# Moving the bias addition of an attention block from the feed-forward units into the attention slots on GpSimd

## The chip, the cores and the metric

The kernel runs on one core of one Trainium2 chip. The metric is the device time of one execution in microseconds. The five engines of the core are TensorE (PE in the profile, with its weight loads as PEld), VectorE (DVE), ScalarE (ACT), GpSimd (POOL) and SyncE (SP, which only issues transfers here).

## What is computed

Sixteen batches of 128 tokens with 512 features go through a cross-attention block (32 query heads in 8 groups, head width 16) and a gated feed-forward block in fp8, each with a layernorm ahead and a residual addition behind:

```python
def _L0_xattn_ref(q, k, v, Wq, Wk, Wv, Wfc, bfc):
    ...
    score = jnp.einsum('bhqd,bhkd->bhqk', qh, kh) / math.sqrt(HEAD_DIM)
    attn = jax.nn.softmax(score, axis=-1)
    out = jnp.einsum('bhqk,bhkd->bhqd', attn, vh)
    out = out.transpose(0, 2, 1, 3).reshape(N, S_, EMBED)
    return out @ Wfc.T + bfc
...
x = x + _L0_xattn_ref(_layernorm(x, axis=-1), ctx_2048, ctx_2048, L0_xattn_Wq, L0_xattn_Wk, L0_xattn_Wv, L0_xattn_Wfc, L0_xattn_bfc)
x = x + _L0_ffn_ref(_layernorm(x, axis=-1), L0_ffn_w_gating, L0_ffn_w_linear)
```

`bfc` is the vector of 512 biases of which the change speaks.

## The kernel before

Each engine has its own program, written out in order by hand; semaphores tie them together. The batches go in eight pairs (p = 0 to 7, pair p holds batches 2p and 2p + 1), and q = p + 1 is the next pair, whose keys, values, queries and scores are prepared while pair p is worked on. For each pair every engine runs two loops.

The first is the **slots**, n = 0 to 19 (`SLOTS`). Sixteen of them (`TILES`, 8 groups for each of 2 batches) make one tile of transposed scores each: TensorE multiplies (`scores_t`, L557), ScalarE takes the exponential twice (`weights`, L838 into p and L841 into phi as fp16), GpSimd computes the rest plo = p - phi (`weights_lo`, L1277), and TensorE multiplies plo and phi with the values (`weigh_values`, L577 and L579) `LAG` = 3 slots later. "Plo tile n" below is the one of slot n. GpSimd also has in the slots: the layernorm's rstd for the next pair (`norm_rstd`, slot 0), two parts of the split of the values (`values_rest`, L1265, slot 5, called vrest; `values_low`, L1271, slot 7; in pair 0 a slot earlier) and in slot 8 `norm2_rstd` (L1256) for the second batch of the pair before. VectorE sums the heads (`sums`, L1081 and L1083), divides into `ao` (L1093), and in slot 8 does `residual` of that same batch and in slot 10 its `norm2_apply` (L1120), which waits for the rstd. TensorE's slots hold the down projection of earlier pairs (L668) and projections of the next pair as well. In the last pair there is no next one, and `turn_out` (L595, the transposition of `ao`) of batch 14 stands in slot 13.

The second loop is the **units**, k = 0 to 7 (`UNITS`): the up projections of the pair before (`up`, L649) on TensorE, gelu and copies on ScalarE, products and row maxima on VectorE. GpSimd has there the rstd of the pair's first batch (k = 1), and `context_lo` (L1261), plus `chunk_clamp` of weights (L1297) in pairs 0 and 1.

The bias is added to the tokens that wait in `xr`, by GpSimd, one instruction per batch of 128 x 512 numbers:

```python
def add_bias(q, i):
    x1 = xr[:, (NB * q + i) % RING, :]
    if q == 0 and i == 0:
        pool.wait_ge(b_in, 16)
    pool.wait_ge(xn_ok, NB * q + i + 1)
    pool.tensor_tensor(x1, x1, bias[:, :], ALU.add).then_inc(xb_ok, 1)
```

`xn_ok` says that layernorm has read the tokens (slot 2 of the pair before), and `residual` (L1107) waits for `xb_ok`: for the first batch of a pair in unit 1 of that pair, for the second in slot 8 of the next pair. The two additions of pair 0 are made ahead of the loops.

Of the kernel before, what the change touches and what calls it, by code (L numbers as in the profile page):

```python
# [20 lines left out]
NB = 2  # L21
TOK = NB * SEQ
NP = BATCHES // NB
# [52 lines left out]
S_EARLY = {True: {n: 1 for n in range(13, 20)}, False: {15: 1, 16: 1, 17: 1, 18: 2}}  # L76
M_EARLY = {True: {n: 1 for n in range(14, 20)}, False: {16: 1, 17: 1, 18: 1}}
EARLY_BANK = ("G1", "T0", "T1")
BIAS_UNIT = (0, 0)
S_NORM = 0  # L80
CTX_UNIT = (0, 1, UNITS - 3)
CHAIN_E = dict(turn=0, project=(4, 5, 6, 7), residual=8, rstd=8, norm=9, turn2=13)
# [18 lines left out]
def up_chain(p):  # L101
    return NB * p + (p == NP - 1)


def chains(p):

    got = ([(CHAIN_0, 0)] if p == 1 else []) + ([(CHAIN_E, NB * p - 1)] if p else [])
    return got + ([(CHAIN_LAST, BATCHES - 2)] if p == NP - 1 else [])
# [34 lines left out]
def xattn_ffn_kernel(nc, x_d, ctx_d, w_d, bfc_d, out_d):  # L143
    ctx = ExitStack()
    with ctx:
# [110 lines left out]
        def chunk_place(c):  # L256
            name = W_PLACE[c]
            if name[0] == "s":
                return stage[:, int(name[2]), :]
            if name[0] in "qlg":  # L260
                return {"q": raw, "l": raw_l, "g": raw_g}[name[0]][:, int(name[1]), :]
            r = int(name[1])
            return xr[:, r:r + 2, :].rearrange("p b n -> p (b n)")
# [7 lines left out]
        def chunk_in(c):  # L271
            return w_in[W_PLACE[c]], 16 * W_PLACE[:c + 1].count(W_PLACE[c])
# [975 lines left out]
        def _(pool):  # L1248
            def norm_rstd(q):
                pool.wait_ge(var1_ok, q + 1)  # L1250
                pool.tensor_tensor(rstd1[:, :], var1[:, :], half_neg[:, :], ALU.pow).then_inc(rstd1_ok, 1)

            def norm2_rstd(b):
                i = b % NB
                pool.wait_ge(var2_ok, b + 1)
                pool.tensor_tensor(rstd2[:, i:i + 1], var2[:, i:i + 1], half_neg[:, 0:1], ALU.pow).then_inc(rstd2_ok, 1)  # L1256

            def context_lo(q, h):
                rows = slice(2 * h, 2 * h + 2)
                pool.wait_ge(c_hi, 2 * q + h + 1)  # L1260
                pool.tensor_tensor(cx[:, 1, rows, :], cin[:, rows, :], cx[:, 0, rows, :].bitcast(F32), ALU.subtract).then_inc(c_lo, 1)  # L1261

            def values_rest(q):
                pool.wait_ge(v_hi, q + 1)
                pool.tensor_tensor(vrest[:, :, :].rearrange("p b (g d) -> p b g d", g=GROUPS),  # L1265
                                   vsum[:, :, :].rearrange("p b (g d) -> p b g d", g=GROUPS),
                                   vt[:, q % 2, :, :, 0:HD], ALU.subtract).then_inc(v_rest, 1)

            def values_low(q):
                pool.wait_ge(v_mid, q + 1)  # L1270
                pool.tensor_tensor(vt[:, q % 2, :, :, 2 * HD:3 * HD], vrest[:, :, :].rearrange("p b (g d) -> p b g d", g=GROUPS),  # L1271
                                   vt[:, q % 2, :, :, HD:2 * HD], ALU.subtract).then_inc(v_ok, 1)

            def weights_lo(p, n):
                e = TILES * p + n
                pool.wait_ge(phi_ok, e + 1)
                pool.tensor_tensor(plo[:, e % PBUF, :], p32[:, e % P32BUF, :], phi[:, e % PBUF, :],  # L1277
                                   ALU.subtract).then_inc(plo_ok, 1)
# [7 lines that stand above are left out]
# [9 lines left out]
            def chunk_clamp(c):  # L1295
                pool.wait_ge(*chunk_in(c))
                pool.tensor_scalar(chunk_place(c), chunk_place(c), FP8_MAX, -FP8_MAX, ALU.min, ALU.max).then_inc(w_clamp, 1)  # L1297
# [30 lines left out]
            for p in range(NP):  # L1328
                first, last, q = p == 0, p == NP - 1, p + 1
                for n in range(SLOTS):  # L1330
                    if n < TILES:
                        weights_lo(p, n)
                    if q < NP:
                        if n == S_NORM:
                            norm_rstd(q)
                        if n == S_V[first][1] + 2:
                            values_rest(q)
                        if n == S_V[first][1] + 4:
                            values_low(q)
                    if p < 2 and n in CLAMP_SLOTS[p]:  # L1340
                        chunk_clamp(clamped.pop(0))
                    for chain, b in chains(p):
                        if n == chain["rstd"]:
                            norm2_rstd(b)
                for k in range(UNITS):
                    if not first and k == 1 + last:
                        norm2_rstd(up_chain(p))
                    if p < 2 and k in CLAMPS_UP[p]:
                        chunk_clamp(clamped.pop(0))
                    for i in range(NB):  # L1350
                        if q < NP and k == BIAS_UNIT[i]:
                            add_bias(q, i)
                    if q + 1 < NP and 0 <= k - CTX_UNIT[min(p, 2)] < 2:
                        context_lo(q + 1, k - CTX_UNIT[min(p, 2)])

# [33 lines left out]
```

## Time and profile before

| | |
|---|---|
| median of 3 runs | 454.75 us (453.87 to 456.79) |
| the profiled execution | 456.79 us, of which the span from the first to the last instruction is 454.8 us |
| TensorE busy | 424.9 us (93%) |
| VectorE busy | 330.5 us (73%) |
| ScalarE busy | 313.8 us (69%) |
| GpSimd busy | 239.8 us (53%), 228 instructions |
| mean granted TensorE clock | 0.966 of full speed |

Busy time is the sum of an engine's instructions; a stretch in which an engine is busy can still be one in which it holds nobody up. The middle pairs (2 to 6) repeat at a distance of 50.4 us.

### The profile page before, as it was taken

The page shows a single profiled execution, that of the slowest core. Times are in us where ns is not written, and L with a number is a line of the kernel's source. Part 1 is how long each engine was busy: PE and PEld are TensorE (multiplying, and loading weights), DVE is VectorE, ACT ScalarE, POOL GpSimd, SP SyncE. Part 2 cuts the span into 40 slices and gives each one's busy share as a digit, 9 for nine tenths or more (in the row PEclk, how much of TensorE's full clock was granted, in tenths as well). Part 3 has the DMA queues.
Part 4 walks back from the last instruction along what each step waited for, and adds up shares of the span by engine and source line. Part 5 has one row for each costly group of instructions (what it writes and reads, how often), then busy time and mean ns, then how long its engine had stood idle before and what let it go on. Part 6 is the DMA issues. An engine that isn't in the chain of part 4 may idle for free.

```text
span 454.8 us, 9696 instructions
## 1 busy us (share of the span) xinstructions
PE 424.9 (93%) x3596; PEld 329.1 (72%) x3596; DVE 330.5 (73%) x687; ACT 313.8 (69%) x576; POOL 239.8 (53%) x228
## 2 busy tenths in 40 slices
PE   6887889799899999999999999999999998999997
PEld 6755756577677778787877778787877785568783
DVE  4776578888987589767897689758987676666351
ACT  6845958685798747974697748974698647865450
POOL 5575996694639702883168603983178502950000
PEclk9966958899999999999999999999999999999999
DMA  8894598286503370145303460236203330000001
GB/s 277 305 251 163 146 340 234 66 303 143 188 1 89 94 190 4 43 123 117 95 5 95 114 163 1 67 101 156 56 20 100 76 88 3 25 25 1 2 25 69
DMA packets 21231, 49.66 MB, mean 109 GB/s; under 512 B 4672, under 2 KB 5184, under 8 KB 21184
## 3 DMA queue, kind: packets, MB, share of 16 engines
q1 hardware_dynamic: 20828, 48.22, 37.2%
q10 hardware_dynamic: 356, 0.82, 0.6%
q8 instruction: 29, 0.48, 0.5%
q14 instruction: 18, 0.15, 0.1%
HBM read 23.86 MB, written 4.19 MB: 62 GB/s over the span
## 4 chain that ended last, share of the span: by engine, by line
PE 69%; DVE 15%; POOL 6%; ACT 4%; issue 3%; DMA 2%; ACTq 1%; POOLq 0%; DVEq 0%
PE bank L649 21%; PE bank L668 11%; PE bank L451 7%; PE bank L452 6%; PE bank L453 6%; PE bank L557 5%; DVE mneg L1070 4%; POOL plo L1277 4%; PE bank L528 4%; PE bank L486 2%; PE bank L577 2%; PE bank L579 2%; DMA qs<-cq 2%; DVE osum L1083 2%; PE bank L497 1%
## 5 line engine op out<-in xcount | busy, mean ns | idle before, releaser
L1277 POOL TENSOR_TENSOR plo<-p,phi 128x512 f16<-128x512 f32 x128 | 152.6, 1204 | 70.3 <-ACT phi L841 69.5
L649 PE MATMUL bank<-x2T,wgate 128*128 128x256 fp8e4 x1024 | 125.1, 273 | 0.0
L649 PEld LDWEIGHTS bank<-x2T,wgate 128*128 128x128 fp8e4 x1024 | 94.7, 98 | 22.0 <-issue 5.6
L1070 DVE TENSOR_REDUCE mneg<-bank 128x4 fp32r<-128x512 f32 x128 | 84.5, 684 | 16.1 <-PE bank L528 15.9
L838 ACT ACTIVATE p<-bank 128x512 f32<-128x512 f32 x128 | 77.6, 606 | 21.2 <-PE bank L557 20.3
L841 ACT ACTIVATE phi<-bank 128x512 f16<-128x512 f32 x128 | 77.5, 605 | 0.0
L864 ACT CAST ff<-bank 128x512 bf16<-128x512 f32 x64 | 37.5, 585 | 46.0 <-PE bank L649 46.0
L528 PE MATMUL bank<-kmask,cq 128*128 128x512 f32 x128 | 60.1, 495 | 4.6 <-DVE mneg L1070 3.0
L668 PE MATMUL bank<-wlin,act 128*128 128x512 fp8e4 x224 | 64.3, 378 | 0.0
L557 PE MATMUL bank<-qs,ks 98*128 98x512 f32 x128 | 55.3, 432 | 4.5 <-ACT phi L841 2.4
L860 ACT ACTIVATE gate<-bank 128x512 bf16<-128x512 f32 x64 | 38.2, 597 | 26.0 <-PE bank L649 25.9
L577 PEld LDWEIGHTS bank<-vt,plo 128*128 128x128 f16 x512 | 32.1, 98 | 28.9 <-issue 19.1
L577 PE MATMUL bank<-vt,plo 128*128 128x49 bf16 x512 | 45.9, 190 | 2.1 <-POOL plo L1277 1.2
L579 PE MATMUL bank<-vt,phi 128*128 128x49 bf16 x512 | 43.9, 186 | 0.0
L451 PE MATMUL bank<-cx,wq 128*128 128x256 f32 x112 | 39.8, 356 | 0.8 <-DVE cx L1002 0.8
L1126 DVE TENSOR_TENSOR prod<-gate,ff 128x512 bf16<-128x512 bf16 x64 | 30.2, 472 | 13.1 <-ACT ff L864 13.1
L1261 POOL TENSOR_TENSOR cx<-cin,cx 128x512 fp32r<-128x512 f32 x14 | 18.1, 1296 | 38.6 <-ACT cx L788 38.6
L1256 POOL TENSOR_TENSOR rstd<-var,half_neg 128x1 f32<-128x1 f32 x16 | 9.1, 569 | 55.3 <-DVE var L1113 55.3
L1083 DVE TENSOR_REDUCE osum<-bank 128x128 f32<-128x384 f32 x64 | 35.7, 557 | 2.2
L451 PE MATMUL bank<-wfc,aoT 128*128 128x512 f32 x64 | 31.5, 493 | 3.8 <-DVE aoT L1002 3.7
L579 PEld LDWEIGHTS bank<-vt,phi 128*128 128x128 f16 x512 | 33.4, 98 | 0.0
L528 PEld LDWEIGHTS bank<-kmask,cq 128*128 128x128 f32 x128 | 25.1, 201 | 10.3 <-DVE mneg L1070 6.6
(117 smaller groups left out, 823.1 us busy)
## 6 DMA issues: line engine op xcount, KB each, us to landing
qs<-cq SPq DMA_DIRECT2D x90, 128.0 KB, 2.4
stage<-in_w SPq DMA_DIRECT2D x15, 512.0 KB, 6.7
ks<-khl SPq DMA_DIRECT2D x96, 64.0 KB, 2.0
cin<-in_ctx SPq DMA_DIRECT2D x8, 512.0 KB, 4.1
xr<-in_x SPq DMA_DIRECT2D x16, 256.0 KB, 3.2
out<-xr SPq DMA_DIRECT2D x16, 256.0 KB, 2.5
raw_l<-in_w SPq DMA_DIRECT2D x4, 512.0 KB, 8.9
raw_g<-in_w SPq DMA_DIRECT2D x4, 512.0 KB, 9.6
```

Of the source, the lines that this page charges most:

```text
L451: pe.matmul(out, a[1], b[0], start=first, stop=False)
L528: pe.matmul(bank_of("S", q, i, s)[:, :], cq[:, 0, j, tok(i)], kmask[:, 2 * half:2 * half + 2, :, tok(i)], start=True, stop=True).then_inc( ...
L557: pe.matmul(T[n % 2][:, :], ks[rows, p % 2, g // 2, g % 2, tok(i)], qs[rows, g // 2, :, tok(i)], start=True, stop=True).then_inc(st_done, 1)
L577: pe.matmul(out, plo[:, (TILES * p + n) % PBUF, j * SEQ:(j + 1) * SEQ], vt[:, p % 2, i, g, :], start=True, stop=False)
L579: mm = pe.matmul(out, phi[:, (TILES * p + n) % PBUF, j * SEQ:(j + 1) * SEQ], vt[:, p % 2, i, g, :], start=False, stop=True)
L649: mm = pe.matmul(out[:, h * TOK:(h + 1) * TOK], wgate8[:, UH * v + h, kk, part, :], x2T[:, pair, kk, :], start=kk == 0, stop=kk == KT - 1)
L668: mm = pe.matmul(lin_bank(b)[:, :], act_tile(b // NB)[:, h, b % NB, :], wlin8[:, h, :], start=h == 0, stop=h == HT - 1)
L838: act.activation(p32[:, e % P32BUF, :], T[n % 2][:, :], ACT.Exp, scale=QUARTER).then_inc(p32_ok, 1)
L841: act.activation(phi[:, e % PBUF, :], T[n % 2][:, :], ACT.Exp, scale=QUARTER).then_inc(phi_ok, 1)
L1070: dve.tensor_reduce(dst[:, :, 2 * half:2 * half + 2, j].rearrange("p a r -> p r a"), bank_of("S", q, i, s)[:, :].rearrange("p (r a k) -> p ...
L1083: dve.tensor_reduce(osum[:, b, :].rearrange("p (h d) -> p h d", h=UHEADS), o[:, :, 0:VPARTS * HD].rearrange("p h (a d) -> p h d a", a=VPARTS),
L1277: pool.tensor_tensor(plo[:, e % PBUF, :], p32[:, e % P32BUF, :], phi[:, e % PBUF, :], ALU.subtract).then_inc(plo_ok, 1)
```

## The change

`BIAS_UNIT`, which put both additions for the next pair into unit 0, becomes `BIAS_SLOT`, which puts the additions of pair p itself into its slots 5 and 8, for p = 1 to 7. Fourteen instructions move; none is added or left out.

```diff
-BIAS_UNIT = (0, 0)
+BIAS_SLOT = (5, 8)
...
                     if p < 2 and n in CLAMP_SLOTS[p]:
                         chunk_clamp(clamped.pop(0))
+                    for i in range(NB):
+                        if p and n == BIAS_SLOT[i]:
+                            add_bias(p, i)
                     for chain, b in chains(p):
                         if n == chain["rstd"]:
                             norm2_rstd(b)
...
                     if p < 2 and k in CLAMPS_UP[p]:
                         chunk_clamp(clamped.pop(0))
-                    for i in range(NB):
-                        if q < NP and k == BIAS_UNIT[i]:
-                            add_bias(q, i)
```

On GpSimd, from slot 2 of pair 1 to its unit 1 (plo is L1277, vrest and vt the split of the values, the stage row a clamp of weights):

```order
 L1277 TENSOR_TENSOR plo<-p,phi 128x512 x4
 L1265 TENSOR_TENSOR vrest<-vsum,vt 128x256
+L1285 TENSOR_TENSOR xr<-xr,bias 128x512
 L1277 TENSOR_TENSOR plo<-p,phi 128x512 x2
 L1271 TENSOR_TENSOR vt<-vrest,vt 128x16x16
 L1277 TENSOR_TENSOR plo<-p,phi 128x512
+L1285 TENSOR_TENSOR xr<-xr,bias 128x512
 L1256 TENSOR_TENSOR rstd<-var,half_neg 128x1
 L1277 TENSOR_TENSOR plo<-p,phi 128x512 x7
 L1297 TENSOR_SCALAR stage<-stage 128x1024
-L1285 TENSOR_TENSOR xr<-xr,bias 128x512 x2
 L1256 TENSOR_TENSOR rstd<-var,half_neg 128x1
```

One addition now stands between vrest and plo tile 6, the other between plo tile 8 and the rstd; the two behind tile 15 are gone. The middle pairs read the same but for the clamp.

On GpSimd, from the units of pair 6 (first two rows) through the slots of pair 7:

```order
-L1285 TENSOR_TENSOR xr<-xr,bias 128x512 x2
 L1256 TENSOR_TENSOR rstd<-var,half_neg 128x1
-L1277 TENSOR_TENSOR plo<-p,phi 128x512 x9
+L1277 TENSOR_TENSOR plo<-p,phi 128x512 x6
+L1285 TENSOR_TENSOR xr<-xr,bias 128x512
+L1277 TENSOR_TENSOR plo<-p,phi 128x512 x3
+L1285 TENSOR_TENSOR xr<-xr,bias 128x512
 L1256 TENSOR_TENSOR rstd<-var,half_neg 128x1
 L1277 TENSOR_TENSOR plo<-p,phi 128x512 x7
```

In the last pair, which has no vrest and vt, the additions stand behind plo tile 5 and behind plo tile 8, ahead of the rstd. The orders of the other engines are unchanged.

## Rows read from the trace of the kernel before

**Rows 1.** The page, chain that ended last, share of the span by engine.

```profile
PE 69%; DVE 15%; POOL 6%; ACT 4%; issue 3%; DMA 2%; ACTq 1%; POOLq 0%; DVEq 0%
```

**Rows 2.** The page, groups of instructions: busy, mean ns, idle before, releaser.

```profile
L1261 POOL TENSOR_TENSOR cx<-cin,cx 128x512 fp32r<-128x512 f32 x14 | 18.1, 1296 | 38.6 <-ACT cx L788 38.6
L1256 POOL TENSOR_TENSOR rstd<-var,half_neg 128x1 f32<-128x1 f32 x16 | 9.1, 569 | 55.3 <-DVE var L1113 55.3
```

**Rows 3.** Groups of GpSimd, the same columns.

```profile
L1285 POOL TENSOR_TENSOR xr<-xr,bias 128x512 f32<-128x512 f32 x16 | 20.1, 1277 | 4.6 <-DVE wq L1002 4.6
```

**Rows 4.** GpSimd in time, pair 3: start, us, what, idle before.

```profile
190.10 0.67 POOL L1265 TENSOR_TENSOR vrest<-vsum,vt 128x256 f32<-128x256 f32 x1
...
193.00 1.17 POOL L1277 TENSOR_TENSOR plo<-p,phi 128x512 f16<-128x512 f32 x1 [0.84 <-ACT phi L841]
...
194.75 1.18 POOL L1277 TENSOR_TENSOR plo<-p,phi 128x512 f16<-128x512 f32 x1
195.88 0.55 POOL L1256 TENSOR_TENSOR rstd<-var,half_neg 128x1 f32<-128x1 f32 x1
196.38 2.47 POOL L1277 TENSOR_TENSOR plo<-p,phi 128x512 f16<-128x512 f32 x2
...
206.83 2.51 POOL L1285 TENSOR_TENSOR xr<-xr,bias 128x512 f32<-128x512 f32 x2
217.09 0.54 POOL L1256 TENSOR_TENSOR rstd<-var,half_neg 128x1 f32<-128x1 f32 x1 [7.75 <-DVE var L1113]
```

**Rows 5.** TensorE in time, pair 3, slots 12 and 13.

```profile
199.28 0.20 PE L577 MATMUL bank<-vt,plo 128*128 128x49 bf16 x1
...
200.88 0.20 PE L577 MATMUL bank<-vt,plo 128*128 128x49 bf16 x1
```

**Rows 6.** VectorE in time, pair 3.

```profile
192.48 0.69 DVE L1142 TENSOR_TENSOR xr<-xr,bank 128x512 f32<-128x512 f32 x1
...
196.46 1.37 DVE L1120 TENSOR_SCALAR xn<-xr,mv,rstd 128x512 fp8e4<-128x512 f32 x1 [0.34 <-POOL rstd L1256]
...
198.58 0.29 DVE L1093 TENSOR_TENSOR ao<-osum,bank 128x128 f32<-128x128 f32 x1
...
207.95 0.68 DVE L1142 TENSOR_TENSOR xr<-xr,bank 128x512 f32<-128x512 f32 x1
```

**Rows 7.** GpSimd in time, pair 1, slot 5.

```profile
87.17 1.14 POOL L1265 TENSOR_TENSOR vrest<-vsum,vt 128x256 f32<-128x256 f32 x1
```

**Rows 8.** Chain of waits in time, pair 1, slots 7 to 18.

```profile
90.55 1.17 POOL plo L1277
...
92.35 1.12 POOL plo L1277
93.47 0.96 POOL rstd L1256
...
98.04 5.51 POOL plo L1277 x4
...
103.59 0.20 PE bank L577
```

**Rows 9.** GpSimd in time, pair 7, slot 6.

```profile
390.93 1.16 POOL L1277 TENSOR_TENSOR plo<-p,phi 128x512 f16<-128x512 f32 x1 [0.23 <-ACT phi L841]
```

**Rows 10.** Chain of waits in time, pair 7, slots 8 to 13.

```profile
395.24 0.51 POOL rstd L1256
...
395.77 1.37 DVE xn L1120
...
397.89 0.30 DVE ao L1093
...
398.33 0.63 PE bank L595 x4
```

**Rows 11.** TensorE in time, pair 7, slot 12.

```profile
396.92 0.20 PE L577 MATMUL bank<-vt,plo 128*128 128x49 bf16 x1 [0.19 <-POOL plo L1277]
```

**Rows 12.** Line 1120 on VectorE: duration ns min, median, max.

```profile
L1120 DVE TENSOR_SCALAR xn<-xr,mv,rstd x16: 546/1061/1378, 82.8 to 416.3; 128x512 fp8e4<-128x512 f32 x16
```

## The prediction

> **What bounds the kernel now.** I read the chain of waits first. TensorE carries 69% of it, VectorE 15%, GpSimd only 6% [rows 1]. So an instruction on GpSimd costs something only where GpSimd is on that chain or close behind it, and the whole question is where the two places of the bias addition lie against it. One pair of batches has 20 attention slots (the loop over n) and then 8 feed-forward units (the loop over k). For each pair I put GpSimd's instructions in order of time beside TensorE's and VectorE's. In the slots GpSimd makes one plo tile per slot and TensorE uses it three slots later. In the units it has almost nothing to do: the 16 small rstd instructions waited 55.3 us in all for VectorE, and the 14 context subtractions waited 38.6 us for ScalarE [rows 2].
>
> **What leaves.** Fourteen bias additions of 1.28 us mean (two of the sixteen, those of pair 0, stay where they are) [rows 3]. Issued one behind the other they take 1.25 us each: 2.51 us for two at 206.83, and then GpSimd stands idle for 7.75 us before the rstd at 217.09, which waits for VectorE's variance [rows 4]. Taking 2.5 us out ahead of an idle time of 7.75 us moves nothing on GpSimd. The other side is VectorE, which is on the chain just there. Its addition at L1142 took 0.68 us at 207.95, beside the bias on GpSimd, and 0.69 us at 192.48 without it [rows 6]. I find no slowdown to give back. The removal is worth 0, in each of the seven places. In the units of pair 0 the instruction behind the bias waits for ScalarE as well (it is one of the L1261 group [rows 2]), so 0 there too.
>
> **What is added, middle pairs (2 to 6).** I work in pair 3, slots from about 180 to 206 us; the five pairs repeat one pattern. The first addition comes behind vrest in slot 5. Vrest began at 190.10 and took 0.67 [rows 4]; the addition runs from 190.73 to 191.98. Plo tile 6 starts then, takes about 1.15 us like its neighbours, and is ready near 193.1. Tile 7 had started at 193.00 because it waited for ScalarE, so it starts at 193.10: of 1.25 us only 0.1 is left. TensorE wants tile 6 only three slots on. This one is covered by GpSimd's own idle time. The second addition is in slot 8, between tile 8 and the rstd. Tile 8 went from 194.75 to 195.9, rstd started at 195.88, tile 9 at 196.38 [rows 4]. All of these now come 1.25 + 0.1 = 1.35 us later: rstd at 197.23, tile 9 from 197.73 to about 198.9. The tiles behind it are late as well, by less and less, since GpSimd has idle time for some of them.
>
> Who waits? TensorE takes tile 9 at 199.28 [rows 5]. The tile lands near 198.9, some 0.35 us before that. That is the thinnest cover of the change. The second waiter is VectorE. Its normalisation at 196.46 waits for the rstd and moves 1.35 us to 197.8; it took 1.37 us, and behind it on VectorE stand the sums of heads, whose result (ao, 198.58 plus 0.29) TensorE needs for the product at 200.88 [rows 5, 6]. Ao moves from 198.87 to about 200.2, which is 0.6 us ahead of 200.88. So both waits end before TensorE asks. I take 0 for each of the five pairs; below nothing I exclude, for nothing leaves this stretch. If the cover is gone, the cost is what tile 9 is late beyond 0.35 us, five times.
>
> **Pair 1.** Here GpSimd is the chain. Vrest runs from 87.17 to 88.3 [rows 7], the first addition then ends at 89.55, tile 6 ends at 90.7, and tile 7, which began at 90.55, starts 0.1 us late [rows 7, 8]. Tile 8 follows at 92.45, then the second addition, then the rstd. The rows from 92.35 to 103.54 are GpSimd alone without any gap to speak of, tiles 9 to 15 included, and TensorE starts at 103.59 on the last tile [rows 8]. Nothing in that stretch can take in 1.25 us. I put +1.35 us on the path, with bounds of 1.0 (some of the later tiles had also been held by ScalarE or by a weight conversion of VectorE) and 1.8. After that the units of pair 1 begin with TensorE work at once, so the shift should stay; a part of these units is paced by VectorE and by weights coming in, and in the other bound all of it is swallowed there, 0.
>
> **Pair 7 (the last).** It has no keys, values or queries of a next pair to prepare, so slots are shorter and GpSimd has less idle time. After the first addition (tile 6, at 390.93, would move to about 391.9 [rows 9]), tiles 7 and 8 are at most 0.6 and 0.1 us late. Behind tile 8 the chain runs: rstd on GpSimd 395.24, normalisation on VectorE 395.77, sums, ao at 397.89, and TensorE's transposition of ao at 398.33 [rows 10]. The second addition is put into exactly this chain, ahead of the rstd: 1.25 us plus 0.1 left from the first. TensorE already waited 0.19 us for plo tile 9 at 396.92 [rows 11]; that tile is 1.35 us late too. Both routes give the same number, so +1.35 us. From 398.33 on, TensorE is nearly full to the end and everything in it is ordered behind that transposition. Bounds 0.9 and 1.6.
>
> **Sum.** 0 (removal) + 0 (five middle pairs) + 1.35 (pair 1) + 1.35 (pair 7) = +2.7 us. The profiled execution took 456.79 us, of which the span is 454.8; so it would become 459.5, +0.59%. It is the longest of the three runs; on their median of 454.75 the same 2.7 us give **457.4 us**.
>
> **A rule weighed.** VectorE's normalisation to fp8 took 546 ns at the least and 1378 ns at the most over 16 times [rows 12], and the long one of pair 3 began just behind a plo tile on GpSimd. The Trainium skill, page "SBUF — State Buffer", section "Who interferes with whom", says that VectorE's two-port modes and GpSimd share a port pair that one instruction holds to its end while the other stands still. The trace agrees: 1378 less 546 ns is 0.83 us, less than one plo tile. What it would do here is the second rival.
>
> **Rivals.** First, *swallowed*: the shift of pair 1, or of both pairs, is taken in later (in pair 1's units, where VectorE and the arriving weights set a part of the pace). Against it: no idle TensorE time of that size stands on the chain behind either place. It gives 454.75 to 456.1.
>
> Second, *a collision in the middle pairs* (slower than forecast and slower than before): the added instruction makes VectorE and GpSimd meet at new moments, and one of the two is held for up to 0.83 us, in the stretch from the second addition to tile 9. Point of decision: tile 9 later than the 0.35 us of cover. Price: (0.83 - 0.35) = 0.5 us in each of five pairs, 2.4 us on top, 459.8 in all. For it speaks the thin cover; against it, that while the second addition and the rstd run (195.98 to 197.73 by the steps above) VectorE has only work that reads PSUM, and waits for the rstd itself, so that normalisation and tile 9 meet as they did before. The page named above is its source as a rule; the 0.83 us is the trace's.
>
> Third, *a gain from the emptied turn*: if GpSimd's 2.5 us had been slowing VectorE's chain between slots and units, say by 0.5 us in each of seven turns, 3.5 us would come back and the result be 453.9. Against it stand the two equal L1142 rows [rows 6].
>
> **How the numbers follow.** A measurement of this kernel cannot tell apart less than about 1%, or 4.5 us. Chances: forecast 0.64, swallowed 0.18, collision 0.14, gain 0.04. The forecast's own bounds are 1.9 to 3.4 us of cost; with the runs' own spread (453.87 to 456.79) the range that leaves out no more than 2 in 10 goes from 454.4 (most of the swallowed case) to 460.2 (the collision). Over 1% slower means above 459.3: the collision and a tail of the forecast, 0.18. Over 1% faster means below 450.2, which only a larger gain than any row shows would give: 0.03. The rest, 0.79, is within 1%.
>
> **What the changed kernel's profile would show.** In pair 3 the rstd of slot 8 about 1.35 us later against the start of the slots, and no wait of TensorE at L577 for plo; the middle pairs no longer than they were. In pair 1 plo tile 15 ending about 1.35 us later, with TensorE's product behind it. In pair 7 the transposition of ao at 1.35 us later against the pair's start. In the turns GpSimd's idle time before the rstd grows from 7.75 to some 10 us. The prediction is wrong if the middle pairs grow, if the last pair has cover that I didn't see, or if the turns shrink.

## Result: slower by 4.5%, most of it in pairs whose normalisation waited for GpSimd

The changed kernel took 476.79 us (median of 4 runs, 473.19 to 478.74) against 455.77 us of the kernel before (453.87 to 457.62): a ratio of 1.0453, 95% interval 1.0367 to 1.0539. The forecast was 457.4 us with 460.2 as its upper end. Ratios are taken over the runs in the faster of the kernel's two states, so they need not equal the quotient of the medians given. The profiled execution took 473.64 us, its span 471.7 us. I compare it with the profiled execution of before, span 454.8; what follows accounts for these 16.9 us of span, while the medians of the timed runs lie 21.0 us apart.

The first reading is the length of each pair, from the start of its plo tile 0 to that of the next pair's (for pair 7 to the end). The third row is a second profile of the changed kernel, taken later as a control (e9 below).

| us | pair 0 | 1 | 2 | 3 | 4 | 5 | 6 | 7 |
|---|---|---|---|---|---|---|---|---|
| before | 43.70 | 55.73 | 50.36 | 50.38 | 50.37 | 50.39 | 50.36 | 71.20 |
| changed | 40.10 | 57.33 | 53.16 | 54.73 | 54.72 | 50.40 | 54.73 | 73.98 |
| changed, again | 42.30 | 59.04 | 50.36 | 50.39 | 54.58 | 54.58 | 54.61 | 72.51 |

The middle pairs are of two kinds. Some are as long as before to 0.02 us; the others are 4.2 to 4.4 us longer (one, pair 2 of the changed kernel, 2.8), and which ones they are differs from one execution to the next. Four of them make 15.9 us, where the whole span grew by 16.9; pair 1 gives 1.6 and pair 7 gives 2.8, while pair 0 was 3.6 us shorter. The change takes only the two additions out of its units; in other profiles with the same pair 0 (e9, e3 to e8, e11, e12) it took 40.42 to 45.14 us, so I don't put the 3.6 us down to the change.

The page of the changed kernel, the chain by engine and the groups of L1120 and L577:

```profile
PE 53%; DVE 18%; POOL 18%; ACT 4%; issue 3%; DMA 2%; POOLq 0%; DVEq 0%; ACTq 0%
...
L577 PE MATMUL bank<-vt,plo 128*128 128x49 bf16 x512 | 46.2, 190 | 14.6 <-DVE ao L1093 11.1
...
L1120 DVE TENSOR_SCALAR xn<-xr,mv,rstd 128x512 fp8e4<-128x512 f32 x16 | 29.5, 1846 | 15.9 <-POOL rstd L1256 15.9
```

TensorE's share of the chain fell from 69% [rows 1] to 53%, GpSimd's rose from 6% to 18%. The mean of the normalisation L1120 is 1846 ns over 16 instructions, and TensorE waited 11.1 us at L577 for VectorE's ao. The spread of that one instruction (duration in ns, least, median and most), of which before stands in [rows 12]:

```profile
L1120 DVE TENSOR_SCALAR xn<-xr,mv,rstd x16: 546/1313/4742, 79.9 to 433.1; 128x512 fp8e4<-128x512 f32 x16
```

Its work is the same, and its least and median are about what they were; its longest is 4742 ns instead of 1378. Here it is in pair 3. GpSimd in time in the changed kernel (start, us, instruction), against [rows 4]:

```profile
191.11 0.67 POOL L1265 TENSOR_TENSOR vrest<-vsum,vt 128x256 f32<-128x256 f32 x1
191.74 1.29 POOL L1285 TENSOR_TENSOR xr<-xr,bias 128x512 f32<-128x512 f32 x1
193.00 2.29 POOL L1277 TENSOR_TENSOR plo<-p,phi 128x512 f16<-128x512 f32 x2
...
195.89 1.16 POOL L1277 TENSOR_TENSOR plo<-p,phi 128x512 f16<-128x512 f32 x1
197.01 1.26 POOL L1285 TENSOR_TENSOR xr<-xr,bias 128x512 f32<-128x512 f32 x1
198.24 0.54 POOL L1256 TENSOR_TENSOR rstd<-var,half_neg 128x1 f32<-128x1 f32 x1
198.75 5.81 POOL L1277 TENSOR_TENSOR plo<-p,phi 128x512 f16<-128x512 f32 x5
209.41 1.17 POOL L1277 TENSOR_TENSOR plo<-p,phi 128x512 f16<-128x512 f32 x1 [4.85 <-ACT phi L841]
```

VectorE in the same stretch, against [rows 6]:

```profile
198.81 4.74 DVE L1120 TENSOR_SCALAR xn<-xr,mv,rstd 128x512 fp8e4<-128x512 f32 x1 [1.70 <-POOL rstd L1256]
203.47 0.20 DVE L1081 RECIPROCAL bank<-bank 128x8 f32<-128x8 f32 x1
203.71 0.56 DVE L1083 TENSOR_REDUCE osum<-bank 128x128 f32<-128x384 f32 x1
204.30 0.29 DVE L1093 TENSOR_TENSOR ao<-osum,bank 128x128 f32<-128x128 f32 x1
```

TensorE, the first product of plo tile 10 (slot 13), against the row 200.88 of [rows 5]:

```profile
204.65 0.20 PE L577 MATMUL bank<-vt,plo 128*128 128x49 bf16 x1 [2.62 <-DVE ao L1093]
```

The rstd began 198.24 - 191.11 = 7.13 us after vrest, before it was 5.78: 1.35 us later, as forecast. Tile 9 began right behind it, and the normalisation was issued at 198.81, 0.06 us after tile 9, just as before. But before it ran between tiles 9 and 10. Here tiles 9, 10, 11 and 12 went through one behind the other, at 1.12 us each, and it ended at 203.55. Below I call such a normalisation, of over 1.5 us, *held*. It came in at the handover from tile 12 to tile 13, though no idle time of GpSimd stands there. ScalarE's phi of tile 12 and of tile 13, and the plo tiles 11 and 13:

```profile
201.28 0.60 ACT L841 ACTIVATE phi<-bank 128x512 f16<-128x512 f32 x1
202.56 0.59 ACT L841 ACTIVATE phi<-bank 128x512 f16<-128x512 f32 x1
```

```profile
200.99 1.17 POOL L1277 TENSOR_TENSOR plo<-p,phi 128x512 f16<-128x512 f32 x1
203.22 1.34 POOL L1277 TENSOR_TENSOR plo<-p,phi 128x512 f16<-128x512 f32 x1
```

Tile 12 could start from 201.88 on, 0.28 us before tile 11 ended, and it went ahead of VectorE. Tile 13 could start from 203.15 on, only 0.12 us before tile 12 ended, and here VectorE got in; the record of tile 13 is 1.34 us long where its neighbours have 1.16. Behind the normalisation stood the sums and ao, and TensorE waited 2.62 us for ao. Then the clock: busy time, granted clock (1.00 is 2.4 GHz) and the rest by stretch,

```profile
195.00:199.00 4.00, 4.00 (x48) 3.20 (x47) 2.16 (x7) 2.80 (x7) 4.00 (x6) 1.00 0.45 109
199.00:204.50 5.50, 3.02 (x29) 2.25 (x24) 5.43 (x4) 3.62 (x7) 5.50 (x5) 1.00 0.46 160
204.50:208.50 4.00, 3.85 (x30) 3.00 (x31) 1.66 (x5) 0.79 (x2) 0.06 (x1) 0.57 0.00 0
```

TensorE was busy 3.02 of 5.5 us while it waited, and the granted clock of the stretch behind was 0.57, so for most of it the lower level of 1.2 GHz. The pair of L668 products there took 1.03 us, against 0.59 beside the same place at the full clock. The wait (2.62 us) and the slow stretch together are the 4.35 us of the pair. Pair 2 was held just as long (4.74 us) and its clock stayed at 1.00: it grew by 2.80 us. So the wait alone is worth 2.6 to 2.8 us and the slow stretch about 1.55. The page's row of the granted clock in 40 slices of 11.8 us shows the three slow stretches, in the slices of pairs 3, 4 and 6 (200, 259 and 366 us); before, that row has nothing but nines from the tenth slice on.

```profile
PEclk9979898899999999989999899999999899999999
```

In pair 5 of the same execution the normalisation came through after one tile, as before, and that pair cost nothing:

```profile
308.26 1.37 DVE L1120 TENSOR_SCALAR xn<-xr,mv,rstd 128x512 fp8e4<-128x512 f32 x1 [1.70 <-POOL rstd L1256]
```

In pair 7 the place of the second addition is seen as forecast, and something beside it. The chain in order of time:

```profile
409.69 1.16 POOL plo L1277
410.85 1.23 POOL xr L1285
412.07 0.52 POOL rstd L1256
412.62 1.37 DVE xn L1120
...
414.74 0.30 DVE ao L1093
...
415.17 0.63 PE bank L595 x4
```

```profile
395.00:399.00 4.00, 2.42 (x12) 0.92 (x10) 2.16 (x5) 3.97 (x9) 1.16 (x1) 1.00 0.00 0
399.00:402.80 3.80, 3.69 (x24) 2.32 (x25) 0.78 (x2) 3.35 (x8) 3.42 (x4) 0.55 0.02 5
```

From tile 8 to the transposition of ao it is 415.17 - 409.69 = 5.48 us; before it was 398.33 - 394.08 = 4.25, so 1.23 us more by the addition. Another 1.5 us was lost ahead of that, in slots 1 to 4, where the granted clock was 0.55 after a stretch in which TensorE was busy 2.42 of 4.00 us. In the same 4 us TensorE was busy 2.77 us before and 2.41 us in the second profile of the changed kernel, and the clock fell in neither. In that second profile pair 7 was 72.51, 1.31 us longer than before.

### The profile page after: what moved, and what is told of

Read it like the earlier page. It is cut to its first block, busy times and chain, and to the rows that moved or that the text cites. A ratio compares the mean times of both kernels' runs of the same rounds, so it can differ in the third digit from the quotient of the medians.

```text
span 471.7 us, 9696 instructions
## 1 busy us (share of the span) xinstructions
PE 427.8 (91%) x3596; PEld 330.7 (70%) x3596; DVE 345.2 (73%) x687; ACT 314.7 (67%) x576; POOL 239.3 (51%) x228
## 3 DMA queue, kind: packets, MB, share of 16 engines
HBM read 23.86 MB, written 4.19 MB: 59 GB/s over the span
## 4 chain that ended last, share of the span: by engine, by line
PE 53%; DVE 18%; POOL 18%; ACT 4%; issue 3%; DMA 2%; POOLq 0%; DVEq 0%; ACTq 0%
PE bank L649 20%; POOL plo L1277 12%; PE bank L668 7%; PE bank L451 5%; DVE xn L1120 5%; PE bank L452 4%; PE bank L453 4%; DVE mneg L1070 4%; PE bank L528 4%; PE bank L557 3%; POOL xr L1285 3%; DVE osum L1083 2%; DMA qs<-mrow 2%; PE bank L486 1%; ACT phi L841 1%
## 5 line engine op out<-in xcount | busy, mean ns | idle before, releaser
L1277 POOL TENSOR_TENSOR plo<-p,phi 128x512 f16<-128x512 f32 x128 | 152.0, 1207 | 71.0 <-ACT phi L841 70.5
L668 PE MATMUL bank<-wlin,act 128*128 128x512 fp8e4 x224 | 66.4, 389 | 0.0
L528 PE MATMUL bank<-kmask,cq 128*128 128x512 f32 x128 | 58.7, 481 | 5.3 <-DVE mneg L1070 3.5
L577 PEld LDWEIGHTS bank<-vt,plo 128*128 128x128 f16 x512 | 32.3, 98 | 42.6 <-issue 19.8
L557 PE MATMUL bank<-qs,ks 98*128 98x512 f32 x128 | 56.5, 441 | 4.7 <-ACT phi L841 2.4
L577 PE MATMUL bank<-vt,plo 128*128 128x49 bf16 x512 | 46.2, 190 | 14.6 <-DVE ao L1093 11.1
L451 PE MATMUL bank<-cx,wq 128*128 128x256 f32 x112 | 41.1, 367 | 1.6 <-DVE cx L1002 1.6
L1120 DVE TENSOR_SCALAR xn<-xr,mv,rstd 128x512 fp8e4<-128x512 f32 x16 | 29.5, 1846 | 15.9 <-POOL rstd L1256 15.9
L1126 DVE TENSOR_TENSOR prod<-gate,ff 128x512 bf16<-128x512 bf16 x64 | 31.2, 487 | 13.1 <-ACT ff L864 13.1
```

The costliest lines, as they stand in the source:

```text
L451: pe.matmul(out, a[1], b[0], start=first, stop=False)
L528: pe.matmul(bank_of("S", q, i, s)[:, :], cq[:, 0, j, tok(i)], kmask[:, 2 * half:2 * half + 2, :, tok(i)], start=True, stop=True).then_inc( ...
L557: pe.matmul(T[n % 2][:, :], ks[rows, p % 2, g // 2, g % 2, tok(i)], qs[rows, g // 2, :, tok(i)], start=True, stop=True).then_inc(st_done, 1)
L577: pe.matmul(out, plo[:, (TILES * p + n) % PBUF, j * SEQ:(j + 1) * SEQ], vt[:, p % 2, i, g, :], start=True, stop=False)
L668: mm = pe.matmul(lin_bank(b)[:, :], act_tile(b // NB)[:, h, b % NB, :], wlin8[:, h, :], start=h == 0, stop=h == HT - 1)
L1120: dve.tensor_scalar(xn2[:, :], xr[:, b % RING, :], mv2[:, i, 0:1], rstd2[:, i:i + 1], ALU.subtract, ALU.mult, saturate=False).then_inc(xn2 ...
```

## Experiments

Theory **S** was formed from the above: the normalisation is held off the port that VectorE and GpSimd share for as long as GpSimd has one instruction released behind the other. Against it stood **L**: the rstd is simply late, and late rstds make late pairs; and **C**: two more GpSimd instructions in the slots are too many, wherever they stand. Edits are against the changed kernel unless said.

**e1, only the slot 5 addition.**

```diff
-                    for i in range(NB):
-                        if p and n == BIAS_SLOT[i]:
-                            add_bias(p, i)
+                    if p and n == BIAS_SLOT[0]:
+                        add_bias(p, 0)
...
+                    if p and k == 0:
+                        add_bias(p, 1)
```

> Only the addition of a pair's first batch is in slot 5; the second stands in unit 0 of its own pair, so nothing stands between plo tile 8 and the rstd. Theory S (a starved VectorE: its normalisation, a two-port instruction, cannot start while GpSimd has one released instruction behind the other): the rstd is at most 0.1 us late, tile 10 is still released only just before tile 9 ends, the normalisation takes 1.37 us as before, middle pairs 50.4 us; pair 1 +1.3; span about 456.3. Rival L (plain lateness of the rstd by the addition): the same here, since the rstd is not late. Rival C (it is the number of additions in the slots that costs, by 2 us each): middle pairs 52.5, span about 464.

Measured: 456.21 us (8 runs), ratio 0.9977 (0.9931 to 1.0022) to the kernel before; span 457.3; middle pairs 50.37 to 50.39; pair 1 57.03, pair 7 71.69. One addition in slot 5 costs nothing that can be measured, so C is out. One normalisation (pair 5) took 2.50 us: it lost to tile 10 as well and came in ahead of tile 11, and the pair was 50.39 us long all the same. A hold by one more instruction is covered.

**e2, only the slot 8 addition.**

```diff
-                    for i in range(NB):
-                        if p and n == BIAS_SLOT[i]:
-                            add_bias(p, i)
+                    if p and n == BIAS_SLOT[1]:
+                        add_bias(p, 1)
...
+                    if q < NP and k == 0:
+                        add_bias(q, 0)
```

> Only the addition of the second batch is in slot 8, ahead of the rstd; the first is in unit 0 of the pair before. Theory S: normalisation 4.74 us in most middle pairs, these 53 to 54.7 us long; span 468 to 472. Rival L: 1.25 us late and no more, within the cover of TensorE, middle pairs 50.4, span about 457. Rival C: middle pairs 52.5, span about 463.

Measured: 456.97 us (8 runs), ratio 1.0022 (0.9975 to 1.0069); span 456.5; middle pairs 50.38 to 50.39; all their normalisations 1.37 or 1.38 us.

S missed here as I had put it, and L's 457 us and 50.4 us came out; L falls only with e3. The rstd was 1.25 us late and tiles 10 and 11 were released behind tile 9 as in the changed kernel (phi of tile 10 was ready 1.4 us before tile 9 ended, in the changed kernel 1.5), and nothing was held. So released work behind the normalisation isn't enough. Both additions are needed for the damage, each alone does none.

**e3, the addition behind the rstd.**

```diff
-                    for i in range(NB):
-                        if p and n == BIAS_SLOT[i]:
-                            add_bias(p, i)
+                    if p and n == BIAS_SLOT[0]:
+                        add_bias(p, 0)
                     for chain, b in chains(p):
                         if n == chain["rstd"]:
                             norm2_rstd(b)
+                    if p and n == BIAS_SLOT[1]:
+                        add_bias(p, 1)
```

> As the changed kernel, but in slot 8 the rstd goes first and the addition stands behind it, so the rstd is 0.1 us late instead of 1.35. Theory S: the normalisation meets the addition with plo tiles 9, 10 and 11 already released behind it; it takes 4 to 6 us in most middle pairs, these 52 to 55 us long; span 465 to 473. Rival L (the lateness of the rstd is what counts): normalisation at most 1.4 us, middle pairs 50.4, span about 457.

Measured: 467.16 us (2 runs), ratio 1.0233 (1.0128 to 1.0337), span 464.5. Pairs 2 to 4 took 50.4 us, pairs 5 and 6 took 54.7, and their normalisations 5.97 and 5.98 us. The longest one:

```profile
L1120 DVE TENSOR_SCALAR xn<-xr,mv,rstd x16: 546/1117/5977, 80.3 to 425.9; 128x512 fp8e4<-128x512 f32 x16
```

L falls: the rstd was on time and two pairs were late. The hold is longer by one instruction, the addition. S had expected it in most middle pairs; it came in two of five.

**e5, GpSimd waits for the normalisation.**

```diff
+                    if p and n == 9:
+                        pool.wait_ge(xn2_ok, NB * p)
                     if n < TILES:
                         weights_lo(p, n)
```

> The changed kernel with one wait more: GpSimd starts plo tile 9 only when the normalisation of slot 10 is done. The rstd is as late as in the changed kernel. Theory S: with GpSimd idle the normalisation takes 0.55 us, is done 0.6 us after the rstd, TensorE is not held in the middle pairs or by less than 0.3 us, these 50.4 to 50.7 us; pair 7 about 72.5, span 455.5 to 458. Rival L (late rstd makes a late pair, whatever the port does): middle pairs stay at 53 to 55 us, span 470 or more, since the wait only adds idle time on GpSimd.

Measured: 463.93 us (2 runs), ratio 1.0162 (1.0050 to 1.0274), span 463.0; middle pairs 50.73 to 50.78. VectorE in pair 3, GpSimd beside it, and TensorE's product of tile 9:

```profile
201.60 0.55 DVE L1120 TENSOR_SCALAR xn<-xr,mv,rstd 128x512 fp8e4<-128x512 f32 x1 [1.67 <-POOL rstd L1256]
```

```profile
201.03 0.53 POOL L1256 TENSOR_TENSOR rstd<-var,half_neg 128x1 f32<-128x1 f32 x1
202.23 4.53 POOL L1277 TENSOR_TENSOR plo<-p,phi 128x512 f16<-128x512 f32 x4 [0.66 <-DVE xn L1120]
```

```profile
203.45 0.20 PE L577 MATMUL bank<-vt,plo 128*128 128x49 bf16 x1 [0.20 <-POOL plo L1277]
```

With the same late rstd, but GpSimd idle, the normalisation took 0.55 us in every pair, and no pair was of the 54 us kind. What remains, 0.37 us a pair, is tile 9: 1.35 us late by the additions and 0.66 by the wait, 2.0 in all. The forecast gave it 0.35 us of cover beyond the 1.35, so 1.70 in all, and 2.0 less 1.70 is 0.3: the cover was read rightly. The span missed the expected 455.5 to 458 by pairs 1 (59.25) and 7 (74.13), where stretches at a granted clock of 0.57 to 0.83 stood that I had not counted.

**e4, slots 11 and 14.**

```diff
-BIAS_SLOT = (5, 8)
+BIAS_SLOT = (11, 14)
```

> The additions stand in slots 11 and 14, behind the normalisation of slot 10 instead of ahead of it. Theory S (starvation by released GpSimd work behind the rstd): up to tile 9 everything is as in the kernel before, so the normalisation takes 1.37 us in all middle pairs, these 50.4 us; pair 1, whose slots GpSimd bounds, +2 to +3; span 456 to 459. Rival C (two additions anywhere in the slots are too many for GpSimd): middle pairs 51.5 or more, span 461 or more.

Measured: span 455.9, middle pairs 50.37 to 50.41, all normalisations there 1.37 or 1.38 us, pair 1 57.42, pair 7 72.59. Pair 1 grew by 1.7 us where 2 to 3 were expected, and the span lies 0.1 below the range. The two timed runs were 457.88 and 467.30, too far apart for a verdict; the profile shows none of the long pairs. In the middle pairs two more instructions of GpSimd cost nothing here.

**e12, slots 11 and 14 again**, the same edit (it ran last).

> The kernel of e4 (additions in slots 11 and 14) once more, since one of its two runs took 467.30 us beside a profile with no held normalisation. Theory K (GpSimd's idle time ahead of tile 7 protects the normalisation of slot 10): no held normalisation in this profile either, and runs at 454 to 460 us, ratio 1.000 to 1.006 to the kernel before; the 467.30 was an outlier. Rival: the late additions make some other wait that comes and goes, and several runs are at 464 us or more.

Measured: 459.00 us (5 runs, 455.99 to 465.19) against 454.01 of before, ratio 1.0106 (1.0053 to 1.0159); the profiled execution was the longest, 465.19, span 463.2. Its middle pairs are 50.37 to 50.41 again and their normalisations 1.37 or 1.38 us, so the part that mattered held. But the kernel is about 1% slower than the one before, which neither expectation had: two runs are above 460, only one above 464. Pair 7 is 72.58, in e4 72.59, both at the full granted clock throughout: 1.4 us more than before. Pair 1 is 57.42 us in e4, at the full clock throughout, and 62.36 in e12, with stretches of 0.57 to 0.89; what makes the clock fall there in one execution and not in the next I did not settle. So slots 11 and 14 save the middle pairs and still pay in pairs 1 and 7, as the prediction reckoned for slots 5 and 8.

What then sets e2 and e4 apart from the changed kernel? GpSimd's gaps. In the kernel before and in e2, e4 and e12 GpSimd is idle for 0.84 us ahead of tile 7 [rows 4]. In the changed kernel, e1 and e3 the slot 5 addition fills that gap, and GpSimd runs without any from tile 1 to the normalisation, 14 us. This is theory **K**, and **Q** is its rival: only the number of tiles released behind the rstd counts. The next two separate them.

**e7, both additions in slot 8.**

```diff
-BIAS_SLOT = (5, 8)
+BIAS_SLOT = (8, 8)
```

> Both additions stand in slot 8 ahead of the rstd. GpSimd keeps its idle time ahead of plo tiles 6 and 7 and gets twice the backlog at tile 9; the rstd is 2.5 us late. Theory K (the normalisation loses the port only where GpSimd has run without a gap since slot 1; one idle time ahead of tile 7 prevents it): 1.37 us in all five middle pairs; only TensorE's cover is overdrawn, 51 to 51.5 us a pair, span 460 to 463. Theory Q (only the number of released tiles behind the rstd decides): held in most middle pairs, 4.7 us or more, these 55 to 57 us, span 475 or more.

Measured: 468.17 us (2 runs), ratio 1.0264 (1.0127 to 1.0401), span 464.2; middle pairs 51.18 to 51.21, all normalisations 1.37 us. GpSimd in pair 3:

```profile
194.81 1.17 POOL L1277 TENSOR_TENSOR plo<-p,phi 128x512 f16<-128x512 f32 x1 [0.84 <-ACT phi L841]
...
197.68 2.52 POOL L1285 TENSOR_TENSOR xr<-xr,bias 128x512 f32<-128x512 f32 x2
200.14 0.56 POOL L1256 TENSOR_TENSOR rstd<-var,half_neg 128x1 f32<-128x1 f32 x1
200.66 5.83 POOL L1277 TENSOR_TENSOR plo<-p,phi 128x512 f16<-128x512 f32 x5
```

**e8, a gap put into the changed kernel.**

```diff
+                    if p and n == 8:
+                        pool.wait_ge(phi_ok, TILES * p + 10)
                     if n < TILES:
                         weights_lo(p, n)
```

> The changed kernel, but plo tile 8 waits until ScalarE has made phi tile 9, which gives GpSimd an idle time of 0.9 us ahead of tile 8 and makes all behind it as much later, so that the backlog at tile 9 is larger than in the changed kernel. Theory K: the normalisation takes 1.37 us in all middle pairs; these 51 to 51.5 us (cover of tiles 8 and 9 overdrawn), span 459 to 463. Theory Q: held in most middle pairs as in the changed kernel or more, 54.7 us or more, span 472 or more.

Measured: 464.65 us (2 runs), ratio 1.0187 (1.0050 to 1.0324), span 464.7; middle pairs 51.03 to 51.05; all normalisations 1.37 us. GpSimd in pair 3:

```profile
195.78 2.32 POOL L1277 TENSOR_TENSOR plo<-p,phi 128x512 f16<-128x512 f32 x2
198.04 0.69 POOL L1271 TENSOR_TENSOR vt<-vrest,vt 128x256 bf16<-128x256 f32 x1
199.65 1.16 POOL L1277 TENSOR_TENSOR plo<-p,phi 128x512 f16<-128x512 f32 x1 [0.92 <-ACT phi L841]
200.77 1.28 POOL L1285 TENSOR_TENSOR xr<-xr,bias 128x512 f32<-128x512 f32 x1
202.01 0.55 POOL L1256 TENSOR_TENSOR rstd<-var,half_neg 128x1 f32<-128x1 f32 x1
202.52 5.82 POOL L1277 TENSOR_TENSOR plo<-p,phi 128x512 f16<-128x512 f32 x5
```

In the middle pairs both came out where K had put them and far from Q. The spans came out 1.2 us (e7) and 1.7 us (e8) above K's ranges, with pair 7 at 75.49 and 74.63 us and pair 1 at 59.09 in e7. In e8 everything of the changed kernel is there, later still by 0.9 us and with more tiles released (phi of tile 10 was ready 2.5 us before tile 9 ended). One idle time of 0.92 us four instructions ahead of the normalisation, and it was never held. Their own cost against before, 0.66 us (e8) and 0.82 us (e7) a pair, is the overdrawn cover: tile 9 ends 2.32 us (e8) and 2.48 us (e7) later in the pair than before, and less the 1.70 us of the forecast that is 0.62 and 0.78.

**e9, the changed kernel again**, without an edit.

> The changed kernel once more, as a control of how often it happens: theories S and K both expect the normalisation held for 4.74 us in some of the five middle pairs (four in the first profile), each such pair 4.35 us longer (the first of a row 2.8), the others 50.4 us, and a span of 471 to 477.

Measured: 476.58 us (2 runs), span 471.0. Held in pairs 4, 5 and 6 (4.73 us each), not in 2 and 3. The table above has the lengths. The first held pair of the row was 4.2 us longer, not the 2.8 that I expected from the first profile: here the slower clock followed it too.

**e11, the gap early.**

```diff
+                    if p and n == 3:
+                        pool.wait_ge(phi_ok, TILES * p + 5)
                     if n < TILES:
                         weights_lo(p, n)
```

> The changed kernel, but plo tile 3 waits until ScalarE has made phi tile 4: an idle time of GpSimd of about 1 us early in the slots, and none between tile 3 and the normalisation (12 instructions, 11 us). It asks how the run without a gap has to look. Theory K1 (one idle time anywhere after slot 1 is enough): 1.37 us in all five middle pairs, these 50.4 to 51.3 us, span 459 to 464. Theory K2 (what counts is that some 12 instructions stand without a gap ahead of it): held for 4.7 us in two or more middle pairs, these 54.5 us or more, span 467 or more.

Measured: one run, 479.61 us, beside one of before at 458.10; span 477.6. The gap was 0.97 us long, and from tile 3 to the normalisation there was no other:

```profile
194.20 3.40 POOL L1277 TENSOR_TENSOR plo<-p,phi 128x512 f16<-128x512 f32 x3 [0.97 <-ACT phi L841]
197.57 0.68 POOL L1265 TENSOR_TENSOR vrest<-vsum,vt 128x256 f32<-128x256 f32 x1
198.20 1.28 POOL L1285 TENSOR_TENSOR xr<-xr,bias 128x512 f32<-128x512 f32 x1
199.44 2.28 POOL L1277 TENSOR_TENSOR plo<-p,phi 128x512 f16<-128x512 f32 x2
201.68 0.67 POOL L1271 TENSOR_TENSOR vt<-vrest,vt 128x256 bf16<-128x256 f32 x1
202.31 1.16 POOL L1277 TENSOR_TENSOR plo<-p,phi 128x512 f16<-128x512 f32 x1
203.43 1.28 POOL L1285 TENSOR_TENSOR xr<-xr,bias 128x512 f32<-128x512 f32 x1
204.67 0.55 POOL L1256 TENSOR_TENSOR rstd<-var,half_neg 128x1 f32<-128x1 f32 x1
205.18 5.62 POOL L1277 TENSOR_TENSOR plo<-p,phi 128x512 f16<-128x512 f32 x5
```

```profile
L1120 DVE TENSOR_SCALAR xn<-xr,mv,rstd x16: 535/902/5832, 81.9 to 439.1; 128x512 fp8e4<-128x512 f32 x16
```

Held for 5.83 us in pairs 2, 3 and 4 (these 56.2 to 57.7 us), not in 5 and 6 (50.87). A gap somewhere is not enough; it has to be close ahead, which is what the expectation calls K2.

**e10, the kernel before with one wait in the last pair.** It was meant as a version that beats both.

```diff
+                    if last and n == 9:
+                        pool.wait_ge(xn2_ok, NB * p)
                     if n < TILES:
                         weights_lo(p, n)
```

> The kernel before with one wait more, in the last pair alone: GpSimd starts plo tile 9 of pair 7 only when the normalisation of slot 10 is done. The chain through the rstd and the normalisation carries that pair. Theory S: the normalisation finds the port free and takes 0.55 us instead of 1.37, the transposition of ao in slot 13 comes 0.8 us sooner, pair 7 takes about 70.4 us instead of 71.2; plo tile 9 is 0.6 us later and may take back a part through ScalarE. In the measured time this is 0.2%, less than its spread. Rival: tile 9's delay takes the gain's place, pair 7 71.2 to 71.8.

Measured: 454.90 us (12 runs), ratio 0.9994 (0.9971 to 1.0018). The normalisation of pair 7 did take 0.56 us, but from it to the first up projection behind the slots it was 406.87 - 396.43 = 10.44 us, before 406.07 - 395.77 = 10.30: tile 9's delay took the gain's place. Pair 7 itself was 72.87, because its first slots fell into a stretch of granted clock 0.71. No version tried beats the kernel before.

Counted over the middle pairs of all profiles in which GpSimd is busy behind the rstd: where GpSimd had an idle time ahead of tile 6, 7 or 8 (before, e2, e4, e7, e8, e10, e12), 35 of 35 normalisations took 1.37 or 1.38 us. Where it had none from tile 3 or earlier to the normalisation (changed, e9, e1, e3, e11), 13 of 25 were held longer, 12 of them by four or five instructions and one (e1) by two. Two things limit this count. In 20 of the 35 (before, e4, e10, e12) phi of tile 10 was ready only 0.18 to 0.22 us before tile 9 ended, so little stood released behind the normalisation; the gap alone is tested by the 15 of e2, e7 and e8. And the pairs of one execution need not be independent of each other: held ones stand side by side in most profiles.

All 13 holds ended in the same way. Within them VectorE lost each handover at which GpSimd's next tile had been released 0.25 us or more before the end of the one before; it got in at the first one where that was 0.13 us or less, or where GpSimd had to wait for the tile.

All profiles in one table (us; "near" is an idle time ahead of tile 6, 7 or 8):

| kernel | idle time ahead of the rstd | normalisation, five middle pairs | middle pairs | pair 1 | pair 7 |
|---|---|---|---|---|---|
| before | near | 1.37 | 50.36 to 50.39 | 55.73 | 71.20 |
| changed | none | 4.74 x4, 1.37 | 50.40 to 54.73 | 57.33 | 73.98 |
| e9, changed again | none | 4.73 x3, 1.37 x2 | 50.36 to 54.61 | 59.04 | 72.51 |
| e1, slot 5 only | none | 2.50, 1.37 x4 | 50.37 to 50.39 | 57.03 | 71.69 |
| e2, slot 8 only | near | 1.37 | 50.38 to 50.39 | 56.10 | 74.03 |
| e3, behind rstd | none | 5.97 x2, 1.50 x3 | 50.38 to 54.75 | 57.22 | 73.63 |
| e4, slots 11 and 14 | near | 1.37 | 50.37 to 50.41 | 57.42 | 72.59 |
| e12, the same | near | 1.37 | 50.37 to 50.41 | 62.36 | 72.58 |
| e7, slots 8 and 8 | near | 1.37 | 51.18 to 51.21 | 59.09 | 75.49 |
| e8, gap ahead of tile 8 | near | 1.37 | 51.03 to 51.05 | 57.40 | 74.63 |
| e11, gap ahead of tile 3 | far | 5.83 x3, 1.38 x2 | 50.87 to 57.65 | 55.50 | 73.25 |
| e5, GpSimd waits | GpSimd idle | 0.55 | 50.73 to 50.78 | 59.25 | 74.13 |
| e10, before with wait in pair 7 | near | 1.37 | 50.36 to 50.39 | 55.66 | 72.87 |

## Why the prediction was wrong

**The removal, 0:** right. GpSimd's idle time ahead of the rstd in the units grew from 7.75 to 10.22 us, and nothing before or behind it moved; where no normalisation was held, pairs are 50.36 to 50.40 us.

**The slot 5 addition, 0.1 us left:** right by itself (e1). What the prediction praised as cover, GpSimd's own idle time ahead of tiles 6 and 7, was what it used up, and that idle time turned out to have a second use.

**The slot 8 addition, 1.35 us on rstd and tile 9, covered:** the sizes are right (rstd 1.35 us later; pair 5 of the changed kernel, pairs 2 and 3 of e9, and all of e2 cost nothing). The cover of tile 9 was read rightly too: 1.35 plus 0.35 us, and e5, e7 and e8, which overdraw it, cost 0.37, 0.82 and 0.66 us a pair, within 0.1 us of their lateness less 1.70.

**The step that failed** is in the paragraph that asks who waits: "Its normalisation at 196.46 waits for the rstd and moves 1.35 us to 197.8; it took 1.37 us". It kept a duration that is not the instruction's own. 0.55 of these 1.37 us is work (its time with GpSimd idle, e5), 0.82 is waiting for one tile. After the change that wait can be four tiles, 4.19 us. The same step comes back in the rival *a collision in the middle pairs*, which was the right place and the right pair of engines: it was given 0.14, on the ground that "normalisation and tile 9 meet as they did before". They did meet as before (the normalisation started 0.06 to 0.09 us after tile 9, before it was 0.06 to 0.08), and VectorE lost all the same. Its price was held to 0.83 us, one instruction, on the reading that the port is given over at the end of each. The trace has 4.74, 5.83 and 5.98 us. The Trainium skill, "SBUF — State Buffer", "Who interferes with whom", speaks of the second to issue waiting until the first finishes; these rows agree for every normalisation of 1.37 us, and for the long ones show that a waiting VectorE can be passed over at three or four handovers in a row.

**Pair 1, +1.35:** measured +1.6 (57.33 against 55.73), within its bounds of 1.0 and 1.8; over all profiles with both additions in the slots it was between -0.2 (e11, at the full clock throughout) and +6.6 (e12, with stretches at 0.57 to 0.89), so one profile neither confirms nor refutes the size.

**Pair 7, +1.35:** 1.31 in e9, and 1.4 in e4 and e12 for their other slots; in the first profile 2.78, of which 1.5 belong to a stretch at the lower clock that the prediction didn't have.

**The rivals:** *swallowed* did not come, and *a gain from the emptied turn* did not either.

So of the 16.9 us of span, 15.9 are the held normalisations of four pairs and 1.6 and 2.8 are pairs 1 and 7, less the 3.6 of pair 0; 0.2 lies ahead of pair 0. In a held pair the normalisation takes 3.37 us longer (4.74 less 1.37) and starts 1.35 us later, so ao comes 4.72 us later. Before, ao was ready 2.01 us ahead of the product that needs it (198.87 against 200.88 [rows 5, 6]); 4.72 less 2.01 is 2.71, and TensorE's wait was 2.62. In three pairs of four the slow stretch adds some 1.55 us.

**What stays open:** why the port goes to GpSimd again and again only after a long unbroken run, why then in only about half of the pairs, and how long the run has to be. With tile 9 counted, a run of seven instructions (from tile 7 in e7) was never held in five pairs; one of twelve (from tile 3 in e11) was held three times in five. In pair 1 of the changed kernel and of e9 the run is ten (from tile 5, behind an idle time of 2.12 us) and neither was held, but at about one in two that can be chance. Open too is what decides in which executions the granted clock falls in pairs 0, 1 and 7. That it is the shared port was not tried by itself, with a normalisation that doesn't use it; that GpSimd's running is what holds it is shown by e5. The trace of the kernel before speaks for something that depends on where the operands lie: L1120 took 0.55 us in all 7 instances with no GpSimd instruction beside them and 0.86 to 1.38 us in the 9 with one, while the additions L1107 and L1142, which read one operand from the matmul's bank, took 0.67 to 0.69 us in all 32, 20 of them beside GpSimd.

## What to carry to other kernels

When an instruction's duration in a trace has a least value far below its usual one, take the difference as a wait, ask what ends that wait, and price it as lasting until that engine pauses or its next instruction comes late, not as one instruction of it. Idle time of a helper engine that shares a port with VectorE isn't free to fill: before putting work into its last gap ahead of a VectorE instruction on the critical chain, look at what stands unbroken on both sides, or make the helper wait once (e5: no held pair, at 0.37 us a pair). And a change that makes some repeats of a loop long and leaves others as they were is read from the lengths of the repeats first.

## What the runs showed of the hardware that was not expected

A VectorE instruction of 0.55 us was kept waiting while four to five GpSimd instructions of 1.12 to 1.25 us passed it (4.74, 5.83, 5.98 us), though it had started 0.06 to 0.09 us after the first of them. Across all profiles a hold by four or five instructions came in 12 of 25 middle pairs without a near gap on GpSimd and in 0 of 35 with one.

TensorE's granted clock was 0.57 for one stretch behind three of the changed kernel's four long waits (busy 3.02 of 5.5 us ahead of it in pair 3) and stayed at 1.00 behind the fourth; over all profiles it fell behind 11 of the 12 holds by four or five instructions. At the start of pair 7 it was 0.57 to 0.61 in the profiles of the changed kernel, e2, e3, e5 and e10, and 1.00 in the other eight. Between the two profiles of the changed kernel that is worth 73.98 - 72.51 = 1.5 us, as much as the forecast had put on either pair.
